# Cross-attention keys: squares by ScalarE from the PSUM bank, scaling by VectorE from the bank, and a new order of the bridge

## The edit

- `key_take` no longer copies. It does four ScalarE activations `Square` on the 128 columns of each head, straight from the bank, with `accum_out` giving the sum of squares; the squares themselves go to `kf[m]` and are read by nobody.
- `key_stats` keeps only the small `tensor_scalar` on the four sums (L980); the four L976 of each round go away. `rms_stats` gets a parameter, for the query steps, which still use it with the same tensor twice.
- `key_scale` reads the bank in place of `kf[m]`.
- `key` waits for the scaling of the round that used its bank last. Rounds up to b = 3 (`FEW`) have bank4 and bank5 as before, one for each half m; from b = 4 on, even b take bank6 and bank7, which the self-attention's outputs leave at `o_taken` 16.
- Four buffers get waits of their own: `key_take` for the stats of the round before, `key_stats` for its root, `key_root` for its scaling, and the first slot's scores for all scalings in place of all takes. In the opening of the self-attention the `k` product waits for its rows too (`wait_rows`), as `q` did.
- All five lists of `BRIDGE_ORDER` are new. Among the moves: on ACT `norm_hi_0_0` goes from before `p_hi_6_6` to after `p_hi_3_7`, and `value_weight_hi_0_0` from before `exp_0_7` to after `exp_1_7`; on SP `p_turn_3_6` goes in front of `value_load_0_0`; on PE `pv_3_7` goes in front of `p_turn_7_7`.

```diff
+    def key_bank(self, m, b):
+        return self.kbank[m if b <= FEW or b % 2 else 2 + m]
 ...
             if what == "key_root":
                 pool.wait_ge(self.var, b * 2 + (m + 1))
+                after(pool, self.scaled, b * 2 + (m - 1))
 ...
             if what == "key":
-                after(pe, self.k_taken, b * 2 + (m - 1))
-                product(self.nc, self.kbank[m][:], context(self.chip, b), ...
+                if b == FEW + 1:
+                    pe.wait_ge(layer.signals["o_taken"], NB * 2)
+                else:
+                    last_user = b - 1 if b <= FEW else b - 2
+                    after(pe, self.scaled, last_user * 2 + (m + 1))
+                product(self.nc, self.key_bank(m, b)[:], context(self.chip, b), ...
 ...
             if what == "key_take":
                 act.wait_ge(self.k_done, b * 2 + (m + 1))
-                after(act, self.scaled, b * 2 + (m - 1))
-                nc.scalar.activation(self.kf[m], self.kbank[m][:], ACT.Copy).then_inc(self.k_taken, 1)
+                after(act, self.var, b * 2 + (m - 1))
+                for i in range(GH):
+                    at = slice(i * P, (i + 1) * P)
+                    last = nc.scalar.activation(self.kf[m][:, at], self.key_bank(m, b)[:, at], ACT.Square,
+                                                accum_out=self.ss[m][:, i:i + 1])
+                last.then_inc(self.k_taken, 1)
 ...
             if what == "key_stats":
                 dve.wait_ge(self.k_taken, b * 2 + (m + 1))
-                rms_stats(nc, dve, self.kf[m], self.junk, self.ss[m], self.ve[m], self.squares,
-                          b * 2 + m).then_inc(self.var, 1)
+                after(dve, self.root, b * 2 + (m - 1))
+                nc.vector.tensor_scalar(self.ve[m], self.ss[m], 1.0 / P, EPS, ALU.mult, ALU.add).then_inc(self.var, 1)
 ...
-                    last = nc.vector.scalar_tensor_tensor(out=self.kw[m][:, at], in0=self.kf[m][:, at],
+                    last = nc.vector.scalar_tensor_tensor(out=self.kw[m][:, at], in0=self.key_bank(m, b)[:, at],
                                                           scalar=self.rk[m][:, i:i + 1], in1=self.wrow, ...
 ...
     "tensor": """   (from the first key on; before, then after)
-        key_0_0 key_1_0 key_0_1 key_1_1 value_0_0 out_0_6 key_0_2 out_1_6 out_2_6 out_3_6 pv_4_7 pv_5_7 key_1_2 pv_6_7
-        pv_7_7 key_0_3 key_1_3 key_0_4 value_1_0 out_0_7 out_1_7 out_2_7 out_3_7 slot_q_0_0 key_1_4 key_0_5 slot_q_0_1
-        key_1_5 value_1_1 key_0_6 key_1_6 value_0_1 key_0_7 key_1_7 value_1_2 value_0_2 slot_q_0_2 value_1_3 value_0_3
-        slot_scores_0_0 slot_q_0_3 slot_scores_0_1 value_0_4 slot_q_0_4 slot_scores_0_2 slot_q_0_5 value_1_4 ...
+        key_0_0 key_1_0 value_0_0 key_0_1 pv_4_7 out_0_6 key_1_1 pv_5_7 out_1_6 pv_6_7 out_2_6 key_0_2 key_1_2 out_3_6
+        pv_7_7 value_1_0 key_0_3 key_1_3 key_0_4 key_1_4 out_0_7 key_0_5 out_1_7 out_2_7 out_3_7 slot_q_0_0 key_1_5
+        key_0_6 value_0_1 key_1_6 key_0_7 value_1_1 key_1_7 slot_q_0_1 value_1_2 value_0_2 value_1_3 slot_q_0_2
+        value_0_3 value_1_4 slot_scores_0_0 slot_q_0_3 slot_scores_0_1 value_0_4 slot_q_0_4 slot_scores_0_2 slot_q_0_5 ...
     "gpsimd": """   (the first roots, after)
+        o_lo_1_6 p_lo_5_7 key_root_0_0 p_lo_6_7 v_lo_1_7 key_root_1_0 key_lo_0_0 value_weight_lo_1_1 key_root_0_1
+        norm_lo_0_1 key_lo_1_0 key_root_1_1 key_lo_0_1 norm_root_0_2 o_lo_0_7 value_weight_lo_3_1 key_root_0_2 ...
```

More of the change, by code:

```diff
@@ L687, in step @@
                     opening.wait_matrix(pe, ("q", "k", "v").index(what), n)
-                if n == 0 and what == "q" and isinstance(b, int):
+                if n == 0 and what in ("q", "k") and isinstance(b, int):
                     opening.wait_rows(pe, b)
@@ L989 @@
     "tensor": """
[L990 to L994, removed]
@@ new lines @@
+        p_turn_7_6 pv_3_6 scores_3_7 v_1_7 v_2_7 pv_4_6 pv_5_6 v_3_7 pv_6_6 pv_7_6 scores_4_7 scores_5_7 scores_6_7
+        scores_7_7 pv_0_7 pv_1_7 pv_2_7 pv_3_7 p_turn_7_7 key_0_0 key_1_0 value_0_0 key_0_1 pv_4_7 out_0_6 key_1_1
+        pv_5_7 out_1_6 pv_6_7 out_2_6 key_0_2 key_1_2 out_3_6 pv_7_7 value_1_0 key_0_3 key_1_3 key_0_4 key_1_4 out_0_7
+        key_0_5 out_1_7 out_2_7 out_3_7 slot_q_0_0 key_1_5 key_0_6 value_0_1 key_1_6 key_0_7 value_1_1 key_1_7
+        slot_q_0_1 value_1_2 value_0_2 value_1_3 slot_q_0_2 value_0_3 value_1_4 slot_scores_0_0 slot_q_0_3
@@ L1014 @@
     """,
     "scalar": """
-        q_hi_1_7 o_hi_1_5 p_hi_2_6 p_hi_3_6 k_hi_0_7 exp_4_6 v_hi_0_6 k_hi_1_7 exp_5_6 weight_hi_0_6 v_hi_1_6 p_hi_4_6
-        exp_6_6 norm_hi_0_0 p_hi_6_6 exp_7_6 weight_hi_0_7 value_weight_hi_0_0 exp_0_7 value_weight_hi_1_0 exp_1_7
-        p_hi_7_6 p_hi_0_7 value_weight_hi_2_0 exp_2_7 exp_3_7 p_hi_2_7 o_hi_0_6 p_hi_3_7 exp_4_7 exp_5_7 v_hi_0_7
-        exp_6_7 exp_7_7 p_hi_4_7 p_hi_6_7 p_hi_7_7 value_weight_hi_3_0 norm_hi_0_1 o_hi_1_6 key_take_0_0 key_take_1_0
-        value_weight_hi_0_1 value_weight_hi_1_1 v_hi_1_7 norm_hi_0_2 key_take_0_1 query_weight_hi_0_0 o_hi_0_7
@@ L1031 @@
-        value_hi_0_7 value_hi_1_7
+        p_hi_2_6 o_hi_1_5 p_hi_3_6 k_hi_0_7 exp_4_6 q_hi_1_7 v_hi_0_6 exp_5_6 p_hi_4_6 exp_6_6 k_hi_1_7 v_hi_1_6 exp_7_6
+        weight_hi_0_6 p_hi_6_6 exp_0_7 weight_hi_0_7 exp_1_7 value_weight_hi_0_0 p_hi_7_6 p_hi_0_7 exp_2_7
+        value_weight_hi_1_0 exp_3_7 p_hi_2_7 value_weight_hi_2_0 o_hi_0_6 v_hi_0_7 p_hi_3_7 norm_hi_0_0 exp_4_7 exp_5_7
+        p_hi_4_7 exp_6_7 exp_7_7 p_hi_6_7 p_hi_7_7 o_hi_1_6 value_weight_hi_3_0 value_weight_hi_0_1 key_take_0_0
@@ L1057 @@
+        slot_p_split_0_0 next_load_0_1 slot_q_split_0_4 slot_p_split_0_1 slot_load_0_0
     """,
 }
+FEW = 3
 class CrossKeys:
@@ L1166, in step @@
                     pe.wait_ge(layer.signals["k_normed"], NB)
-                after(pe, self.k_taken, b * 2 + (m - 1))
-                product(self.nc, self.kbank[m][:], context(self.chip, b), columns(self.chip.weight(self.k_slots[m])),
+                if b == FEW + 1:
[3 more added lines that the diff above has]
+                    after(pe, self.scaled, last_user * 2 + (m + 1))
+                product(self.nc, self.key_bank(m, b)[:], context(self.chip, b), columns(self.chip.weight(self.k_slots[m])),
                         CH).then_inc(self.k_done, 1)
```

113 lines of the change are left out of this document (57 added, 56 removed).

## What the kernel has to compute

```
x = x + _L0_attn_ref(_layernorm(x), ...)                 # 32 heads of 16
x = x + _L0_xattn_ref(_layernorm(x), ctx_4096, ...)      # 32 query heads, 8 key/value heads of 128

def rmsnorm(x, w, eps=1e-05):
    var = mean(x * x, axis=-1)
    return w * (x * rsqrt(var + eps))
q = rmsnorm((hidden @ q_proj_w.T) by heads, q_norm_w)
k = rmsnorm((ctx @ k_proj_w.T) by heads, k_norm_w)       # 8 batches x 8 heads
v = (ctx @ v_proj_w.T) by heads
out = softmax(q k^T / sqrt(128) + mask) v ;  x += out @ o_proj_w.T
```

## The kernel as it stood

| | us |
|---|---|
| median of 3 runs (lowest, highest) | 1003.66 (998.44, 1005.22) |
| profiled execution, its own time | 1004.14 |
| its span | 1002.4 |
| busy in the span: PE, DVE, ACT, POOL | 900.7, 832.7, 635.4, 673.8 |
| mean granted TensorE clock (1.0 is full speed) | 0.97 |

### One profiled run, no edit

One profiled execution on the slowest core, in us unless ns is written; L12 is line 12 of the kernel. 1 busy time (PEld: TensorE's weight loads), 2 busy tenths in 40 slices (PEclk: granted clock), 3 DMA queues, 4 the chain that ended last, 5 costly groups with the idle time before them and its releaser, 6 DMA issues. The chain is left out here.

```text
span 1002.4 us, 21446 instructions
## 1 busy us (share of the span) xinstructions
PE 900.7 (90%) x6397; PEld 466.2 (47%) x6504; DVE 832.7 (83%) x2090; ACT 635.4 (63%) x1786; POOL 673.8 (67%) x689
## 2 busy tenths in 40 slices
PE   3979997799799999999999999999677887999977
PEld 1445544344344555455555545554234454655543
DVE  6998887689985889899999999898489887777685
ACT  4788887643453666676666767666243487887551
POOL 5897878677783666667666666666086687565583
PEclk9899999799999999999999999999979999999999
DMA  8799999867543666655555555666344499776665
GB/s 350 177 180 160 165 166 184 198 102 164 92 87 93 126 119 125 119 114 126 126 126 116 118 119 126 120 127 117 83 113 106 68 169 157 144 140 117 123 131 147
DMA packets 384304, 136.32 MB, mean 136 GB/s; under 512 B 369760, under 2 KB 370400, under 8 KB 381792
## 3 DMA queue, kind: packets, MB, share of 16 engines
q1 hardware_dynamic: 384224, 135.39, 65.7%
HBM read 42.01 MB, written 2.10 MB: 44 GB/s over the span
## 5 line engine op out<-in xcount | busy, mean ns | idle before, releaser
L157 PE MATMUL bank<-w_hi,hT 128*128 128x512 f16 (+2 forms) x1024 | 319.6, 370 | 16.7 <-DVE big L903 5.7
L157 PE MATMUL bank<-w_hi,small 128*128 128x512 f16 x512 | 164.0, 382 | 9.0 <-DVE small L1561 7.9
L157 PE MATMUL bank<-w_lo,hT 128*128 128x512 bf16 (+2 forms) x458 | 167.5, 368 | 0.0
L157 PEld LDWEIGHTS bank<-w_hi,hT 128*128 128x128 f16 (+1 forms) x1024 | 100.5, 99 | 117.2 <-issue 21.3
L1387 POOL TENSOR_TENSOR small<-small,mhalf 128x4 f32<-128x4 f32 x64 | 64.8, 1013 | 134.1 <-DVE small L980 134.1
L667 POOL TENSOR_TENSOR big<-big 128x512 f16<-128x512 f32 x96 | 112.8, 1182 | 33.8 <-DVE big L946 20.2
L1488 ACT ACTIVATE small<-small 128x128 f32<-128x128 f32 x256 | 98.8, 390 | 0.0
L157 PE MATMUL bank<-w_lo,small 128*128 128x512 bf16 x235 | 89.8, 382 | 0.0
L1403 POOL TENSOR_TENSOR w_lo<-stage,w_hi 128x512 bf16<-128x512 f32 x64 | 84.8, 1325 | 1.1 <-ACT w_hi L1524 1.1
L829 ACT ACTIVATE big<-bank,small 128x128 f32<-128x128 f32 x256 | 72.0, 377 | 20.7 <-DVE small L935 20.6
L1540 DVE TENSOR_TENSOR small<-small 128x512 f16<-128x512 f32 x64 | 79.4, 1240 | 4.6 <-ACT small L1483 4.4
(11 more groups left out here) (208 smaller groups left out, 2146.9 us busy)
## 6 DMA issues: line engine op xcount, KB each, us to landing
stage<-in_weights SPq DMA_DIRECT2D x16, 1024.0 KB, 5.7
stage<-in_weights SPq DMA_DIRECT2D x64, 256.0 KB, 2.9
big<-big SPq DMA_TRANSPOSE x168, 3.4
small<-in_ctxT SPq DMA_DIRECT2D x2, 1024.0 KB, 9.0
big<-in_ctx SPq DMA_DIRECT2D x2, 1024.0 KB, 5.7
out<-x SPq DMA_DIRECT2D x8, 256.0 KB, 2.4
big<-in_vectors SPq DMA_DIRECT2D x5, 256.0 KB, 9.7
x<-in_x SPq DMA_DIRECT2D x2, 512.0 KB, 5.5
```

What stands on the lines that cost most here:

```text
L157: last = nc.tensor.matmul(out, lhs(a, c), rhs(b, c), start=start and n == 0, stop=stop and n == 3 * chunks - 1)
```

## Expected

PE's own work was taken as the floor, with holes made by a full DVE. Profiled 1004.14 - 5.55 (middle of the bridge) - 1.5 (end of the self-attention) = 997.1 us; less 0.48 to the median, 996.6, range 992.6 to 1000.1.

## Timing with the edit

The kernel now needs 0.88% less time.

The changed kernel takes **995.19 us** (median of 10 runs, 991.45 to 998.23), the kernel before on the same chip 1003.97 (998.44 to 1010.47). The ratio is 0.9912 [0.9888, 0.9935]. 996.6 was forecast.

What follows compares the result with a forecast made beforehand.

Steps and rivals of the forecast that it cites:

- DVE: Key steps of the bridge: without squares and with scalings from the bank, DVE loses 36 us (27 at the bound).
- The dearer start from PSUM: Key scalings on DVE: by a skill page, reading PSUM would make 64 scalings dearer by 4.1 us.
- ACT: Key takes in the bridge: four squares take 1.55 us for a 0.592 us copy, 15 us more, hidden in idle time.
- The holds: Key banks in the bridge, held 3.9 to 5.2 us through scaling; early single-banked products wait, costing 1.5 us.
- The holes: PE's first seven idle gaps in the bridge, 8.05 us: all close but 1.0 us; 5.55 us gained after the holds.
- The end of the self-attention: Before the first key product: exps ahead of the weight split's wait for its load win 1.5 us (-1.5 to 3).
- The sign at 194.7 us for the first key: Start of the bridge: the prediction is wrong if the first key product comes later than 194.7 us.
- The whole of it: Rival for bridge and self-attention's end: holds cost nothing, 3 us won there, first key at full clock; about 991 us, chance 0.20.
- The gain was not eaten: Rival for the bridge: holes return under other names, ACT's takes or POOL delaying keys; about 1003 us, chance 0.18.
- The slower case: Rival for early key rounds: POOL's list delays key_root, so held banks make products wait; about 1009 us, chance 0.09.
- A table load: Rival on ACT: Square needs other tables than Exp, two loads around the bridge's key steps; about 999 us, chance 0.05.

Runs made afterwards that it cites:

- experiment 3: The changed kernel with key_scale reading kf[m] in SBUF, not the bank, and key_take waiting for the previous round's scaling; 1007.64 us, ratio 1.0041.
- Experiment 5: The changed kernel with each key square on ScalarE done twice, the first time without a sum, to lengthen the early holds; 996.68 us, ratio 0.9926.
- experiment 7: The changed kernel with value_load_0_0 back in front of p_turn_3_6 on SP; 997.29 us, ratio 0.9938.
- Experiment 6: The changed kernel with FEW = 7: one bank for each half throughout, no second pair; 1028.06 us, ratio 1.0244.
- experiments 3 and 4: The second of the two: the changed kernel with ScalarE copying the bank and VectorE squaring the copy, scaling still from the bank; 1005.57 us, ratio 1.0021.
- experiment 10: The changed kernel again, unchanged, on the chip of experiment 9; 997.33 us, ratio 0.9938.
- experiment 9: The changed kernel with slot_q_0_5 behind the last values on PE, DVE and ACT, and value_lo_1_4 value_lo_0_4 before slot_q_0_4 on DVE; 995.79 us, ratio 0.9923.
- experiment 1: The kernel before with only the five new lists, keeping the old key operations; 1012.7 us, ratio 1.0105.

## Review

### Why the prediction was right

**DVE: right.** The squares are gone, and four scalings from a bank took 1.13 us; 18.1 us were predicted for all, 18.0 were measured. That they do not stretch is seen in the pair above: the scaling at 226.38 ran 1.13 us beside L1145 on POOL at 226.32, the same kind of subtraction beside which four from SBUF had taken 3.26. All 64 took 335 to 353 ns, 63 of them beside work of POOL. With the operand back in SBUF (experiment 3) the mean is 603 ns again. This agrees with the Trainium skill, "SBUF — State Buffer", section "SBUF: two separate sides": VectorE and GpSimd have a pair of ports in common, which one of them holds for a whole instruction, and on VectorE's side an operation with two SBUF inputs contends for it with a GpSimd operation that reads SBUF. The dearer start from PSUM, an estimate of 4.1 us in the prediction from the Trainium skill, "VectorE: DVE Perf Modes", section "The TRN2 errata", is not seen: a scaling from the bank takes as long as the quick ones from SBUF (four in 1.13 us in both).

**ACT: the mechanism right, the size too large.** The four squares of `key_take_0_0` on ACT's timeline:

```profile
198.27 0.28 ACT L1215 ACTIVATE small<-bank 128x128 f32<-128x128 f32 x1 [3.31 <-PE bank L157]
198.44 0.19 ACT L1215 ACTIVATION_READ_ACCUMULATOR small<-bank 128x1 f32 x1
198.54 0.27 ACT L1215 ACTIVATE small<-bank 128x128 f32<-128x128 f32 x1
...
199.20 0.22 ACT L1215 ACTIVATION_READ_ACCUMULATOR small<-bank 128x1 f32 x1
```

They start 0.25 to 0.27 us apart and the take ends after 1.15 us; 0.39 and 1.55 were predicted. The row that I went by has an activation of 368 ns, this one has 281.

**The holds: the term was mis-sized.** 1.5 us were counted, and they cost nothing: no hole in PE is ended by `key_scale`. From a take's start to its scaling's end it is 3.6 to 4.7 us in the rounds 0 to 2, where 3.9 was predicted, so the length was about right. The handoffs were too dear in the sum: from take to stats, root and scaling they took 0.03, 0.08 and 0.04 us in the round of `key_0_1`. And the cover was longer than counted, 5.4 us before `key_0_2` and 4.5 before `key_1_2` in place of 4.55 and 3.9: each `pv` step, counted as nothing, takes 0.3 us of PE. In the six products of b = 1 to 3 the scaling ends 0.7 to 1.6 us ahead of the product's first matmul. Experiment 5 shows how near that is.

**The holes: 8.05 to 0.86,** 1.0 left was predicted, of another kind: `value_lo` has not disappeared, as I had said it would, but keeps 0.35 and 0.51. The hole at the end stayed, as said. Since the holds cost nothing, the bridge gained 7.7 us and not 5.55: 7.2 in these holes. The other 0.5 is what is left over and can't be placed, since the trace before has only 554 records of the bridge's 565 matmuls.

**The end of the self-attention: 0.4 us or nothing, and not 1.5.** The load is issued at 170.34 in place of 169.70 us, and the split that uses it starts at 177.25 in place of 176.42, near the 177.7 predicted. ACT's wait for it fell from 4.29 to 1.41 us, since exps were put in front; but the first key did not come sooner for that. In the nine profiled executions with the new lists and the load in its new place, the time from the mask to the first key scatters between 26.5 and 28.8 us, so a gain of this size can't be told from none. Which step of this sum failed is open: the load came as late as counted, and what held back the first key instead was not followed. Whether `p_turn_3_6` in front is worth its place isn't shown either; experiment 7 has the longest stretch, 29.47 us, but no longer time.

Against the forecast of 997.1 us for the profiled execution, which took 996.17, the bridge gave 2.2 us more and the end of the self-attention 1.1 less. Two stretches without a term, ahead of the mask's load (0.9 shorter) and after the bridge (1.0 longer), nearly cancel in this pair of executions. So the total was better than its terms, and that part is luck. The sign at 194.7 us for the first key was passed by luck too: in the second execution of the changed kernel it comes at 197.56, with the bridge unchanged.

**The rivals.** The whole of it (991) was nearly right for the bridge and wrong for what lies ahead; the first key matmul took 0.59 us as before. The gain was not eaten: POOL is the busiest engine beside PE, but it ends no hole of PE. The slower case named a true mechanism in the wrong rounds: POOL's list, and DVE's with it, does stretch a hold, to 8.6 us in the round of `key_1_3`; in rounds 0 to 2 it doesn't, and later the second pair of banks covers it. Experiment 6 shows what it costs without this cover, 32 us. That is more than the 14.55 that I had priced for other rounds: the six holes alone are 21.6, and slower matmuls, for which I had no term, are most of the rest. A table load was not seen: between 120 and 320 us ACT has no row of one.

**What I had not asked** is whether the parts of the change work without each other. They don't. The prediction costed the operations and the order together, and never one against the other's absence; taken as separate gains, "DVE loses 36 us" and "a new order" would both have had the wrong sign.

**Left open.** Where the rest of experiments 3 and 4 lies: their bridges are 9.8 and 9.1 us longer than the changed kernel's, their medians 12 and 10 (10 and 8 by experiment 10), and runs of one kernel scatter by up to 14 us. Why the last hole keeps its size (experiment 9) was followed only to the two splits in front of it. An order searched for experiment 3's or 4's operations was not tried, so what either part is worth at its own best order is not known.

### What to carry to other kernels

Price an operation that moves between engines by the holes of the order that it lands in: the new operations cost 0.7% in the old lists and took about 1.9% off in the new ones (from +1.05% to -0.88%), and the list that suits them cost 1% with the old ones. A bank that is read in place, and not copied, is held through every step between, with whatever stands ahead of each of them in its engine's queue; add these up, and see whether the next product into that bank stands further away than that, or has another bank. When PE's holes are all ended by an engine that is full, look whether that engine's instructions are stretched before asking for fewer of them.

### What the runs showed of the hardware

- The stretch of a VectorE instruction with two SBUF inputs beside GpSimd is 1.76 times on average over a whole bridge (603 against 343 ns), and one input moved to a bank removes it. It is not even: in experiment 3, 43 of the 64 took 0.34 us, as from the bank, and 21 over 0.4 and up to 1.26, each of these beside work of POOL.
- A hole of PE could cost more than its length. In experiment 3 9.8 us are 6.9 of idle time and 2.9 of slower matmuls; in experiment 1 PE's busy time was 116.6 us for the work that takes 109.5 in the changed kernel. It did not follow each hole: in the 5 us behind one of 2.68 us in experiment 3 the granted clock read 0.66, in the 5 us behind the one of 2.04 in the earlier trace rows it stayed at 1.00.
- Four ScalarE squares of 128x128 from a bank, each with its sum, take about 1.15 us, hardly more than the pitch of their activations: the 211 ns read of a sum mostly runs beside the next square.
- The statistics on four columns (L1251) took 448 ns in the mean in the changed kernel and 251 in experiment 3, with the same instruction and order. One of 0.90 us is shown above; I found no reason for it.
